# The first feed-forward layer in three 2-byte products, with norms, transposes, weight scaling and expert gates in another order

### Which function is being tuned?

```python
x = _layernorm(x + attention0(x))          # 16 heads of 64, then Wp, bp
# feed-forward 0, weights dequantised: w = (q - 128) * scale
h = layernorm_eps(x) * ln_gamma + ln_beta
y = silu(h @ w1 + fc1_bias)                # 128 -> 512
x = _layernorm(x + x + 0.5 * (y @ w2 + fc2_bias))   # 512 -> 128
x = _layernorm(x + attention1(x))          # one head of 128
# experts: RMS norm n, a shared FFN and the top 2 of 8 by sigmoid(n @ router_w.T)
shared = relu(n @ sw1 + sb1) @ sw2 + sb2
comb   = scores of the top 2 over their sum, zero elsewhere
x = _layernorm(x + shared + sum_e comb_e * (relu(n @ ew1_e + eb1_e) @ ew2_e + eb2_e))
```

### What does the change do?

- Feed-forward, first layer: w1 is scaled by 64 and split into a high and a low 2-byte part (ScalarE at unit 153 of the attention loop, VectorE at 155). The turned h is read by its upper halves, and VectorE makes a low part. Each fp32 product becomes three 2-byte products: two with the upper half of h, one with the low part. SiLU undoes the scale.
- Behind the attention loop the last pair is turned ahead of h, VectorE normalises three tiles of h ahead of the last attention output and one behind it, and all of the product with Wp runs ahead of the first layer's products. Its result lies in two banks; VectorE adds it and takes the statistics two tiles at a time, and makes the low part of h between the halves. GpSimd takes the inverse root by halves too.
- The keep-clock products there go from 3 and 0 to 5 and 2.
- ScalarE scales w2 of experts 0, 1, 7 and 8, not 0 to 3: two behind the second chunk's SiLU (three lay ahead of it before, one behind), two behind the second attention's exponentials. Table loads for SiLU and the sigmoid are placed by hand.
- In the expert loop `split_r(1)` comes ahead of finding the two largest, and `choose_gates` one step later.

```diff
+GROUPS = (slice(0, 4), slice(4, 6), slice(6, 8))
+FC1_SCALE = 64.0
...
 def normalise_input(nc, dve, keep, tiles):
 
-    ln, c = keep["ln_in"], tiles[0] // 4
-    dve.wait_ge(ln["rooted"][1], c + 1)
+    ln = keep["ln_in"]
+    dve.wait_ge(ln["rooted"][1], 1 + sum(tiles[0] >= g.start for g in GROUPS[1:]))
...
-def fc1_product(nc, keep, bank, c, f):
-    nc.tensor.matmul(bank, keep["ffn"]["w1"][:, f * P:(f + 1) * P], keep["h_turned"](c), start=True, stop=True).then_inc(
+def fc1_with_upper(nc, keep, bank, c, f):
+
+    part, h_hi = slice(f * P, (f + 1) * P), keep["h_turned"](c).bitcast(BF16).rearrange("p (n two) -> p n two", two=2)[:, :, 1]
+    nc.tensor.matmul(bank, keep["ffn"]["w1_lo"][:, part], h_hi, start=True, stop=False)
+    nc.tensor.matmul(bank, keep["ffn"]["w1_hi"][:, part], h_hi, start=False, stop=False)
+
+
+def fc1_with_lower(nc, pe, keep, bank, c, f):
+    pe.wait_ge(keep["ln_in"]["h_lo_done"], c + 1)
+    nc.tensor.matmul(bank, keep["ffn"]["w1_hi"][:, f * P:(f + 1) * P], keep["h_lo"](c), start=False, stop=True).then_inc(
         keep["ffn"]["fc1_filled"], 1)
+
+
+def lower_of_h(nc, dve, keep, c):
+    h = keep["h_turned"](c)
+    dve.wait_ge(keep["ln_in"]["turned_taken"], c + 1)
+    nc.vector.tensor_tensor(keep["h_lo"](c), h, h.bitcast(BF16).rearrange("p (n two) -> p n two", two=2)[:, :, 1],
+                            ALU.subtract).then_inc(keep["ln_in"]["h_lo_done"], 1)
 
 
 def silu_of(nc, act, keep, y, bank, c, f):
     ffn, n = keep["ffn"], 4 * c + f
     act.wait_ge(ffn["fc1_filled"], n + 1)
-    nc.scalar.activation(y, bank, ACT.Silu, bias=keep["cols"][:, COL_B1 + f:COL_B1 + f + 1]).then_inc(ffn["silu_done"], 1)
+    nc.scalar.activation(y, bank, ACT.Silu, bias=keep["cols"][:, COL_B1 + f:COL_B1 + f + 1], scale=1 / FC1_SCALE).then_inc(
+        ffn["silu_done"], 1)
...
-    WARM_UP, WARM = 14, (3, 0)
+    WARM_UP, WARM = 14, (5, 2)
     BY_VECTOR = (STEPS - 3, STEPS - 1)
     SUMS_AT = ALL - 3
-    QUARTER_AT = 100
+    QUARTER_AT, FC1_HI_AT, FC1_LO_AT = 100, 153, 155
...
+            def last_y():
+                x_bank_free(LAST_Y)
+                pe.wait_ge(o_taken, 2 * STEPS - 2)
+                for t in range(4):
+                    last = nc.tensor.matmul(last_y_banks[t // 2][:, t % 2 * P:(t % 2 + 1) * P], o_turned[:, t * P:(t + 1) * P],
+                                            wp[:, PAIRS - 1, :], start=True, stop=True)
+                    if t % 2:
+                        last.then_inc(last_y_filled, 1)
...
+            use_x(("turn", 1, PAIRS - 1))
             turn_first_h()
             keep_clock_up(nc, bank_m[0], ident, WARM[1])
-            use_x(("turn", 1, PAIRS - 1))
+            last_y()
             pe.wait_ge(exp_done, ALL)
             pe.wait_ge(fq["dequantised"], fq["parts"])
+            pe.wait_ge(fq["w1_split"], 1)
             pe.wait_ge(ln["turned_taken"], 1)
-            fc1_product(nc, keep, fc1_banks[0][:], 0, 0)
-            use_x(("y", 1, PAIRS - 1))
-            for f in range(1, 4):
-                fc1_product(nc, keep, fc1_banks[f][:], 0, f)
+            for f in range(4):
+                fc1_with_upper(nc, keep, fc1_banks[f][:], 0, f)
+            for f in range(4):
+                fc1_with_lower(nc, pe, keep, fc1_banks[f][:], 0, f)
...
+                if G == FC1_HI_AT:
+                    act.wait_ge(fq["dequantised"], 2)
+                    nc.scalar.mul(fq["w1_hi"], fq["w1"][:], FC1_SCALE).then_inc(fq["w1_high"], 1)
...
+            take_turned(("turn", 1, PAIRS - 1))
             act.wait_ge(ln["turned"], 1)
             nc.scalar.activation(keep["h_turned"](0), bank_m[1][:], ACT.Identity, bias=keep["cols"][:, COL_BETA:COL_BETA + 1],
                                  scale=keep["cols"][:, COL_GAMMA:COL_GAMMA + 1]).then_inc(ln["turned_taken"], 1)
-            take_turned(("turn", 1, PAIRS - 1))
...
-                    normalise_input(nc, dve, keep, range(4))
+                    normalise_input(nc, dve, keep, range(3))
                 if G in DEQUANT_AT:
                     dequantise(DEQUANT_AT.index(G))
+                if G == FC1_LO_AT:
+                    dve.wait_ge(fq["w1_high"], 1)
+                    nc.vector.scalar_tensor_tensor(out=fq["w1_lo"], in0=fq["w1"][:], scalar=FC1_SCALE, in1=fq["w1_hi"],
+                                                   op0=ALU.mult, op1=ALU.subtract).then_inc(fq["w1_split"], 1)
+            normalise_input(nc, dve, keep, range(3, 4))
             enter_ffn(nc, dve, keep, 0)
-            add_y(("y", 1, PAIRS - 1))
-            dve.wait_ge(x_free, len(x_uses))
-            sums_of_input(nc, dve, keep, 1)
-            shift_input(nc, dve, keep, 1)
+            for g, bank in enumerate(last_y_banks):
+                dve.wait_ge(last_y_filled, g + 1)
+                xs = X[:, GROUPS[g + 1], :]
+                nc.vector.tensor_tensor(xs, xs, bank[:, 0:2 * P].rearrange("p (t d) -> p t d", d=P),
+                                        ALU.add).then_inc(last_added, 1)
+                dve.wait_ge(last_added, g + 1)
+                sums_of_input(nc, dve, keep, g + 1)
+                shift_input(nc, dve, keep, g + 1)
+                if g == 0:
+                    lower_of_h(nc, dve, keep, 0)
...
-            inverse_root(nc, pool, keep, 0, 0)
+                    inverse_root(nc, pool, keep, 1, GROUPS[0], 1)
+            inverse_root(nc, pool, keep, 0, GROUPS[0], 1)
+            for g in (1, 2):
+                inverse_root(nc, pool, keep, 1, GROUPS[g], g + 1)
...
-    W1_RING, W2_BY_SCALAR = 3, 4
+    W1_RING, W2_BY_SCALAR = 3, (0, 1, 7, 8)
+    W2_BY_GPSIMD = [n for n in range(FFNS) if n not in W2_BY_SCALAR]
...
-        f_banks = [*bank_f, *bank_z, *bank_f, *bank_f]
         bank_t, bank_a, bank_b = [ps(f"bank_t{c}") for c in range(CHUNKS)], ps("bank_a"), ps("bank_b")
+        f_banks = [*bank_f, bank_t[0][:], bank_a[:]]
...
+            inverse_root(nc, pool, keep, 0, slice(4, 8), 3)
             add_b2(0)
-            inverse_root(nc, pool, keep, 1, 1)
-            inverse_root(nc, pool, keep, 0, 1)
...
-                if n >= W2_BY_SCALAR:
+                if n not in W2_BY_SCALAR:
+                    k = W2_BY_GPSIMD.index(n) + 1
                     nc.gpsimd.tensor_scalar(w2[:, n], w2[:, n], W2_SCALE, None, ALU.mult).then_inc(w2_scaled, 1)
                     pool.wait_ge(out_done, 2)
-                    pool.wait_ge(w2_scaled, n + 1 - W2_BY_SCALAR)
+                    pool.wait_ge(w2_scaled, k)
                     nc.gpsimd.tensor_copy(w2_hi[:, n], w2[:, n]).then_inc(w2_high_too, 1)
-                    pool.wait_ge(w2_high_too, n + 1 - W2_BY_SCALAR)
+                    pool.wait_ge(w2_high_too, k)
                 else:
-                    pool.wait_ge(w2_high, n + 1)
+                    pool.wait_ge(w2_high, W2_BY_SCALAR.index(n) + 1)
+                    if n > W2_BY_GPSIMD[0]:
+                        pool.wait_ge(n_ready, OWN)
                 nc.gpsimd.tensor_tensor(w2_lo[:, n], w2[:, n], w2_hi[:, n], ALU.subtract).then_inc(w2_split, 1)
...
-            def second_fc1(f):
-                n = NF + f
+            def second_fc1():
                 pe.wait_ge(turned_taken, 2)
-                pe.wait_ge(f_taken, n - 3 if f < 2 else n - 1)
-                fc1_product(nc, keep, f_banks[n], 1, f)
+                pe.wait_ge(f_taken, 2)
+                for f in range(2):
+                    fc1_with_upper(nc, keep, f_banks[f], 1, f)
+                for f in range(2):
+                    fc1_with_lower(nc, pe, keep, f_banks[f], 1, f)
+                for f in range(2, NF):
+                    fc1_with_upper(nc, keep, f_banks[f], 1, f)
+                    fc1_with_lower(nc, pe, keep, f_banks[f], 1, f)
...
+            nc.scalar.activation(unused[:, 1:2], ln["eps"][:, 0:1], ACT.Silu)
+            for f in range(NF):
+                silu_of(nc, act, keep, y(1, f), f_banks[f], 1, f)
             for done, count in keep["later_counts"]:
                 act.wait_ge(done, 16 * count)
-            scale_w2(range(0, 3))
-            for f in range(NF):
-                silu_of(nc, act, keep, y(1, f), f_banks[NF + f], 1, f)
-            scale_w2(range(3, W2_BY_SCALAR))
-            nc.scalar.activation(unused[:], ln["eps"][:, 0:1], ACT.Sqrt)
+            scale_w2(W2_BY_SCALAR[0:2])
...
+            scale_w2(W2_BY_SCALAR[2:3])
             for i in range(OWN):
                 act.wait_ge(px_filled, i + 1)
                 nc.scalar.copy(px_t[:, own(i)], bank_s[i][:, 0:P]).then_inc(px_in, 1)
+            scale_w2(W2_BY_SCALAR[3:4])
...
+            nc.scalar.activation(unused[:, 2:3], ln["eps"][:, 0:1], ACT.Sigmoid)
...
+            for g in (1, 2):
+                normalise_input(nc, dve, keep, range(GROUPS[g].start, GROUPS[g].stop))
             dve.wait_ge(turned, 2)
             nc.vector.tensor_scalar(h_turned(1), bank_t[1][:], col(COL_GAMMA), col(COL_BETA), ALU.mult, ALU.add).then_inc(turned_taken, 1)
+            lower_of_h(nc, dve, keep, 1)
...
             split_r(0)
```

(65 more changed lines are left out.)

### What did one profiled run look like?

One profiled execution on the slowest core, in us unless ns is written; L12 is line 12 of the kernel. 1 busy time (PEld: TensorE's weight loads), 2 busy tenths in 40 slices (PEclk: granted clock), 3 DMA queues, 4 the chain that ended last, 5 costly groups with the idle time before them and its releaser, 6 DMA issues.

```text
span 405.4 us, 12451 instructions; the slowest of 8 cores (404.9 to 405.7 us)
## 1 busy us (share of the span) xinstructions
PE 387.5 (96%) x3744; PEld 272.0 (67%) x3744; DVE 346.8 (86%) x671; ACT 259.5 (64%) x496; POOL 282.5 (70%) x312
## 2 busy tenths in 40 slices
PE   7999989999999999999999999999999989999895
PEld 6645556676667657656766676667666765778894
DVE  4889979899989999999899899988999776576886
ACT  4776656756675666666656766675666667674763
POOL 1755999897878787786879688866987663894000
PEclk9999999999999999999999999999999999999999
DMA  4651441143124203411441145106311100000000
GB/s 116 155 162 44 105 105 33 26 94 74 27 53 97 64 3 83 111 47 28 89 96 28 28 106 105 28 8 141 91 28 28 28 3 0 15 0 3 2 3 13
DMA packets 24208, 23.01 MB, mean 57 GB/s; under 512 B 6985, under 2 KB 15698, under 8 KB 24146
## 3 DMA queue, kind: packets, MB, share of 16 engines
q1 hardware_dynamic: 23858, 21.70, 22.9%
q10 hardware_dynamic: 288, 0.52, 0.5%
HBM read 9.34 MB, written 0.13 MB: 23 GB/s over the span
## 4 chain that ended last, share of the span: by engine, by line
PE 84%; DVE 5%; issue 4%; DMA 3%; ACT 2%; POOL 1%; DVEq 0%; ACTq 0%; POOLq 0%; SPq 0%
PE bank_m L353 14%; PE bank_o L394 13%; PE bank_s L371 13%; PE bank_s L364 12%; PE bank_o L396 7%; PE bank_x L329 4%; DVE maxes L527 2%; PE bank_x L322 2%; PE bank_x L309 2%; PE bank_x L315 2%; PE bank_x L312 2%; PE bank_s L885 2%; PE bank_s L105 1%; POOL probs_lo L699 1%; PE bank_s L980 1%
## 5 line engine op out<-in xcount | busy, mean ns | idle before, releaser
L507 ACT ACTIVATE probs<-bank_s 128x512 f32<-128x512 f32 x256 | 153.2, 598 | 90.8 <-PE bank_s L371 84.1
L699 POOL TENSOR_TENSOR probs_lo<-probs 128x512 f16<-128x512 f32 x159 | 172.3, 1097 | 45.0 <-ACT probs L507 44.8
L527 DVE TENSOR_REDUCE maxes<-bank_m 128x1 f32<-128x512 f32 x256 | 169.7, 681 | 13.8 <-PE bank_m L353 12.9
L394 PE MATMUL bank_o<-arena,probs 128*128 128x129 f16 x1024 | 122.6, 220 | 1.7 <-POOL probs_lo L699 1.5
L396 PE MATMUL bank_o<-arena,probs_lo 128*128 128x65 f16 x1024 | 115.8, 192 | 0.0
L394 PEld LDWEIGHTS bank_o<-arena,probs 128*128 128x128 bf16 x1024 | 93.8, 97 | 28.9 <-issue 9.7
L396 PEld LDWEIGHTS bank_o<-arena,probs_lo 128*128 128x128 f16 x1024 | 91.4, 97 | 21.8
L353 PE MATMUL bank_m<-ka,qa 128*128 128x512 f16 x256 | 97.4, 381 | 2.7 <-DVE maxes L527 2.3
L371 PE MATMUL bank_s<-qb,kb 65*128 65x512 bf16 x256 | 97.5, 381 | 0.9 <-DMA qb<-negmax 0.9
L364 PE MATMUL bank_s<-qa,ka 128*128 128x512 f16 x256 | 96.9, 378 | 0.0
L620 DVE TENSOR_TENSOR probs_lo<-probs 128x512 f16<-128x512 f32 x97 | 89.5, 924 | 1.1 <-ACT probs L507 0.7
(11 more groups left out here) (277 smaller groups left out, 540.7 us busy)
## 6 DMA issues: line engine op xcount, KB each, us to landing
moe_w<-in_moe_w SPq DMA_DIRECT2D x18, 256.0 KB
qa<-tq_hi SPq DMA_DIRECT2D x32, 128.0 KB, 2.3
ka<-tk_hi SPq DMA_DIRECT2D x16, 128.0 KB, 2.2
ka<-tk_lo SPq DMA_DIRECT2D x16, 128.0 KB, 2.4
kb<-tk_hi SPq DMA_DIRECT2D x16, 128.0 KB, 2.4
qb<-tq_lo SPq DMA_DIRECT2D x16, 128.0 KB, 2.4
probs<-in_xt ACTq DMA_DIRECT2D x2, 256.0 KB, 4.0
probs<-in_wv SPq DMA_DIRECT2D x2, 256.0 KB, 4.0
```

The lines of the kernel that those rows point to most:

```text
L394: nc.tensor.matmul(bank[:, at:at + 2 * E + 1], hi[:, qs], v[:, 0:2 * E + 1], start=(kt == 0 and j == 0), stop=False, skip_group_check=True)
L507: nc.scalar.activation(probs[:, G % RING, :], bank_s[G % 2][:], ACT.Exp, scale=SCALE).then_inc(exp_done, 1)
L527: nc.vector.tensor_reduce(maxes[:, n % 2, j // HALVES, j % HALVES:j % HALVES + 1], bank_m[t % 2][:], AX.X, ALU.max).then_inc(m_reduced, 1)
L699: nc.gpsimd.tensor_tensor(probs_lo[:, G % RING, :], p, hi, ALU.subtract).then_inc(lo_pool, 1)
```

### What were the times without the change?

| what | us |
|---|---|
| median of 3 runs | 407.57 |
| profiled execution, its own time | 408.05 |
| its span on the slowest core (others 404.9 to 405.7) | 405.7 |
| PE / DVE / ACT / POOL busy over the span shown on the page (405.4) | 387.5 / 346.8 / 259.5 / 282.5 |
| granted TensorE clock, all cores | 0.997 to 1.000 |
| first layer norm of the expert block: first own tile (L1162, from 369.29) | 1.02 |
| the same for the second own tile (from 370.49) | 0.35 |

### What did the forecast say?

TensorE was taken to bound the attention loop and nearly all of the feed-forward and expert stages. The terms +1.2 +0.3 +0.2 -1.7 -0.5 summed to -0.5 us, giving 407.1 us, range 405.0 to 409.2.

### Faster or slower?

The kernel now needs 0.72% more time.

| | before | after |
|---|---|---|
| device time, median, us | 407.57 | 410.49 |
| ratio of the times, 95% interval | | 1.0072 (1.0056 to 1.0088) |
| span of the slowest core in the profiled execution | 405.7 | 408.9 |
| spans of the other cores | 404.9 to 405.7 | 406.9 to 408.8 |
| lowest granted clock of a core, mean over its span | 0.997 | 0.996 |

The account below looks back on a forecast made before the run.

Parts of the forecast that it names:

- start of the second attention: Behind the feed-forward: ScalarE's copy of the turned x starts at 350.8 instead of 349.64, +1.2 us, after two w2 scalings and a table load.
- attention loop: In the attention loop: the w1 split costs +0.3 us.
- late scaling and sigmoid's load: The late w2 scaling and the sigmoid's table load ahead of the turned norm cost +0.2 us.
- expert loop: Sigmoid's load and gate search no longer stand between TensorE and the low parts: -1.7 us, 1.5 of it that wait.
- GpSimd out of the way of the own tile's norm: GpSimd is through with w2 when the first own tile is normalised, which takes nearer 0.35 than 1.02 us: -0.5.
- late blocks: In the expert block: the late rectified blocks around the 1.5 us wait raise the counted gain to 1.7 us.
- The second layer's start: Feed-forward, first chunk: SiLU starts later, so the second layer's first products start about 1.5 us after the 337.02 of before.
- The second chunk: Feed-forward: the saving in the second chunk gives the 1.5 us back, so the last product ends as before.
- in time within 0.3: End of the feed-forward: its last product ends as before, within 0.3 us.
- The strongest way to the slow side: First chunk's SiLU clump not made up adds 1.5 us; VectorE's gate backlog stalls the expert loop later: about 410 us.
- a case of 416: Beyond 2% slower, at 416 us, the attention loop would have to slow as well; chance of slower 0.02.

### Why was the prediction wrong?

The prediction was 407.1 us with a range of 405.0 to 409.2, the sum of +1.2 (start of the second attention), +0.3 (attention loop), +0.2 (late scaling and sigmoid's load), -1.7 (expert loop) and -0.5 (GpSimd out of the way of the own tile's norm). Measured were 410.49 against 407.57 us.

**The main cause: the cost of splitting w1 inside the attention loop, put at +0.3, was 1.9 to 2.0 us.** VectorE's operation for the low part of w1 took 1.38 us. VectorE also takes the maxima of the scores there, and TensorE waited 1.6 us for the bank of them that it fills, where it waited 0.2 before. These two operations alone, added to the kernel before, made it 2.5 us slower (ratio 1.0061, 1.0039 to 1.0083). With the low part made by GpSimd the step in the loop vanished. The term had no row behind it, though the prediction itself began with TensorE bounding this loop. In the stretch from 40 to 320 us before the change VectorE was busy for 255.2 of 280 us and TensorE for 275.8: the 1.38 us in VectorE's queue shifted the maxima behind it, and TensorE could not make up for the wait. The loss was also larger than the operation, and the waits shown account for 1.4 us of it. The low part of the probabilities behind it took 1.33 us, where the median before the change is 0.88 and the least 0.67. How long the w1 operation takes with GpSimd idle no run shows; in the changed kernel GpSimd worked beside it all the while, on a low part of its own and then on an addition. In the trace before the change (core 4) the 10 of VectorE's 97 low parts that had no GpSimd work beside them all took 0.68 us, the others 0.67 to 1.53. The Trainium skill, in "GPSIMD Engine Reference", section "8. Key points", says that GpSimd shares its SBUF interfaces with VectorE and that VectorE instructions with two SBUF inputs contend with it. The trace fits that.

**A cause the prediction left out: the granted clock.** It saw that SiLU would start late, but not what TensorE's idle time does. In the changed kernel TensorE stands for 1.43 us ahead of the feed-forward's second layer, and on two of the eight cores the granted clock was then 0.50, which is 1.2 GHz, so that twelve fp32 products took 4.54 us instead of 2.92. Both cores were the slowest, 0.7 to 2.0 us behind the rest; one of them lost 1.6 us against a core that kept its clock. By their mean clocks three further runs had it on one core each (7, 2 and 4), and a metric that takes the slowest core pays whenever one has it. With five dummy products put into the idle time no core fell. That went with 409.90 us instead of 410.49 for the changed kernel, and with a ratio of 0.9999 instead of 1.0018 for the kernel with GpSimd's low part. The price for the slowest core is thus an estimated 0.6 to 0.8 us, less than one core loses, since the cores scatter by as much. The intervals of both pairs overlap, so the size is not shown by them; within the kernel with GpSimd's low part, the five runs in which a core fell took 408.78 to 409.60 us and the two in which none did 407.80 and 408.02. That the idle time is the cause the counts show: 5 of 32 core spans of the changed kernel had a mean clock of 0.996 or less, none of 48 with five products in the idle time; with GpSimd's low part it was 12 of 56, and none of 96 with the products. The Trainium skill ("TensorE: Matmul & The Clock Gate", section "What's actually happening") has a gate in front of the array that passes the full clock, 2.4 GHz, when the array has been busy and half of it, 1.2 GHz, when it has been idle. The two levels in the trace, 1.00 and 0.50, agree with it.

**The expert loop, put at -1.7, gave -1.2.** The mechanism was right. With the low parts of the second rectified block ahead of the gate search and the sigmoid's load out of the loop, the wait for the low parts fell from 1.5 to 0.4 us. With this part alone in the kernel before it took 406.42 us instead of 407.91, and the block was 1.27 us shorter. What was counted too high is what lay around the wait of 1.5: I added 0.2 for late blocks, while 0.4 of the wait stayed, for the gates now stand a step later in VectorE's queue.

**GpSimd out of the way, put at -0.5, did not come.** The norm of the first own tile did fall from 1.02 to 0.35 us. But its start came 0.43 us later, counted from TensorE's last products of the second attention. There the row variance before it waited 0.46 us, until GpSimd's cast of weights was through; whether the cast held it was not tried alone. And behind it the turned norm waits for the sigmoid's load of 1.28 us (TensorE's wait of 0.6), which takes up what was gained: from the norm's start to the first routed expert it is 4.52 us with a norm of 0.35, and it is as long in the kernel with the expert block's part alone, where the norm still takes 1.0. Between the copy of the first turned x and the first routed expert the changed kernel is 0.63 us slower (0.53 and 0.10), where I had -0.3 for this term together with the +0.2 of the late scaling and the sigmoid's load: a miss of 0.9 us.

**The feed-forward came out near the forecast in sum, by luck.** The second layer's start was put at +1.5 beyond the loop and measured +1.81. The low part of h waits behind the first half's statistics, so SiLU starts 3.6 us later beyond the loop, and three SiLU of nearly 0.6 each must then pass ahead of the second layer. The second chunk was to give all of the delay back and gave 1.16 of 1.81. The start of the second attention (the copy of the turned x) was put at +1.2, from ScalarE's scaling of w2, and came at +1.01 beyond the loop. But 0.85 of that is TensorE, which turns this x so much later at the end of the feed-forward, where the prediction had it in time within 0.3. ScalarE adds 0.16. Of the two scalings behind the last SiLU one stood there before, and ScalarE then waited 0.77 us for the turned x, so one scaling of two passes of 0.61 us, less that wait, would have given +0.45 at most. Two errors of opposite sign met. The feed-forward's new order alone was not run; these figures are read from the traces.

The strongest way to the slow side named about 410 us, near the result, but mostly for other reasons: it had a clump of the first chunk's SiLU that the second chunk does not make up, of which 0.65 us came true, and a backlog of gates, of which only the 0.4 us wait is seen, while the loop was held to slow only in a case of 416. Worst was the term for a new operation that was dropped into a stretch that no row was read for.

### What carries over to other kernels?

Before an operation is put into a loop, ask in that loop's window who waits for the engine's queue: with the limiting engine 98% busy and VectorE 91%, a 1.38 us operation cost 1.9 us, and on GpSimd in the same unit it cost nothing that shows. A reorder that clumps a late engine's results makes an idle stretch on TensorE; look at the granted clock of every core behind it, not of one. A delay on one engine costs only what goes beyond its wait in the trace before: ScalarE had 0.77 us to give. A few dummy products that end before the result comes hold the clock; size them by the spacing in the trace (one fp32 product of 128 columns was two records and 0.22 us), since too many delay the real work.

### What was not expected of the hardware?

- TensorE idle for 1.43 us, with three shorter waits of 0.80, 0.32 and 0.30 us in the microseconds before, was followed by half clock on some cores and not on others in the same execution: cores 6 and 7 fell, six cores with the same order of work did not. With the 1.43 us filled and the shorter waits left, none fell. The granted 0.50 stayed on through 2.4 us in which TensorE was busy all the time.
- VectorE's scaled subtraction of an fp32 and a 2-byte operand in SBUF, 128x512, took 1.38 us in the changed kernel and with the split alone, twice the 0.68 of a maximum of the same size, with GpSimd at work beside it both times; GpSimd's plain subtraction for the same result took 1.61.
